# First loads of a two-layer graph network kernel on two DMA queues, small loads joined, first splits divided anew

**Trace summary.** The page is one execution under the profiler, slowest core; times in us unless marked ns, Lnnn a source line. Parts: engine busy times, 40 slices in busy tenths (PEclk is TensorE's granted clock), DMA queues, the critical chain, the costliest instruction groups (busy, mean ns, idle before and its releaser), DMA issues.

```text
span 543.2 us, 10642 instructions
## 1 busy us (share of the span) xinstructions
PE 531.9 (98%) x3637; PEld 490.4 (90%) x3637; DVE 351.8 (65%) x1058; ACT 311.0 (57%) x786; POOL 212.1 (39%) x228
## 2 busy tenths in 40 slices
PE   7899999999999999999999999999999999999996
PEld 6878999989899898999989899898998989899896
DVE  4774675757667485675757667475675757657546
ACT  4555655566555746655566554756655566564542
POOL 2866318072360904408062270814509063271100
PEclk9999999999999999999999999999999999999998
DMA  8630060602507043070612507033070511600002
GB/s 275 226 140 1 30 244 0 238 36 65 206 0 270 0 137 133 11 259 0 214 56 60 211 0 270 0 124 146 0 270 0 192 79 50 222 1 40 1 1 78
DMA packets 15286, 58.23 MB, mean 107 GB/s; under 512 B 1952, under 2 KB 2720, under 8 KB 13472
## 3 DMA queue, kind: packets, MB, share of 16 engines
q1 hardware_dynamic: 15264, 57.94, 29.5%
HBM read 49.55 MB, written 8.39 MB: 107 GB/s over the span
## 4 chain that ended last, share of the span: by engine, by line
PE 92%; DVE 4%; DMA 2%; ACT 1%; issue 1%; SPq 1%; DVEq 0%
PE bank_a L181 16%; PE bank_a L182 16%; PE bank_a L180 16%; PE bank_b L180 14%; PE bank_b L182 14%; PE bank_b L181 14%; DMA y<-in_xT 2%; PE bank_b L273 1%; PE bank_b L274 1%; DVE x L744 0%; DVE v L737 0%; DVE xT_lo L676 0%; DVE stats L748 0%; DVE x_lo L676 0%; DVE stats L787 0%
## 5 line engine op out<-in xcount | busy, mean ns | idle before, releaser
L900 POOL TENSOR_TENSOR adj_lo<-adj_raw,adj_hi 128x512 fp32r<-128x512 f32 x56 | 70.8, 1298 | 264.2 <-ACT adj_hi L486 264.2
L676 DVE TENSOR_TENSOR x_lo<-bank_a,x_hi 128x512 fp32r<-128x512 f32 x62 | 42.8, 691 | 67.7 <-ACT bank_a L576 67.7
L180 PE MATMUL bank_b<-h_hi,adj_hi 128*128 128x256 f32 (+1 forms) x256 | 71.7, 280 | 2.2 <-DVE h_lo L676 2.2
L551 ACT ACTIVATE std<-moments,eps_col 128x1 f32<-128x1 f32 x64 | 18.9, 295 | 92.4 <-DVE moments L757 92.4
L182 PE MATMUL bank_b<-h_hi,adj_lo 128*128 128x256 f32 (+1 forms) x256 | 71.5, 279 | 0.0
L181 PE MATMUL bank_b<-h_lo,adj_hi 128*128 128x256 f32 (+1 forms) x256 | 71.5, 279 | 0.0
L182 PE MATMUL bank_b<-s_hi,adj_lo 128*128 128x256 f32 x232 | 64.1, 276 | 0.0
L180 PE MATMUL bank_b<-s_hi,adj_hi 128*128 128x256 f32 x232 | 64.0, 276 | 0.0
L181 PE MATMUL bank_b<-s_lo,adj_hi 128*128 128x256 f32 x232 | 64.0, 276 | 0.0
L574 ACT ACTIVATE x_hi<-bank_a,b_col 128x512 fp32r<-128x512 f32 x62 | 42.4, 684 | 21.4 <-PE bank_a L182 20.2
L882 POOL TENSOR_TENSOR x1b<-x,b_all 128x256 f32<-128x256 f32 x64 | 46.0, 754 | 17.2 <-DVE x L744 17.2
(11 more groups left out here) (145 smaller groups left out, 1653.8 us busy)
## 6 DMA issues: line engine op xcount, KB each, us to landing
adj_raw<-in_adjT SPq DMA_DIRECT2D x30, 512.0 KB, 5.4
adj_rows<-in_adj SPq DMA_DIRECT2D x14, 1024.0 KB, 9.4
x_raw<-in_x SPq DMA_DIRECT2D x15, 512.0 KB, 7.4
out_y<-y SPq DMA_DIRECT2D x15, 512.0 KB, 2.9
xT_raw<-in_xT SPq DMA_DIRECT2D x14, 512.0 KB, 6.5
w_raw<-in_w SPq DMA_DIRECT2D x4, 256.0 KB, 10.2
adj_rows<-in_adjT SPq DMA_DIRECT2D x2, 512.0 KB, 10.1
xT_raw<-in_xT SPq DMA_DIRECT2D x2, 256.0 KB, 3.6
```

The costliest lines, as they stand in the source:

```text
L180: pe.matmul(acc, st[0], mv[0], start=start, stop=False)
L551: act.activation(std1[:, j:j + 1], moments1[:, j, 1:2], ACT.Sqrt, bias=eps_col[:, :]).then_inc(std1_ready, 1)
L676: return dve.tensor_tensor(lo, full, hi.bitcast(F32), ALU.subtract)
L900: pool.tensor_tensor(adj_lo[:, s, k, :], raw[:, k, :], adj_hi[:, s, k, :].bitcast(F32), ALU.subtract).then_inc(adj_split, 1)
```

**Starting point.**

| what | value |
|---|---|
| time, median of 3 | 545.93 us (545.26 to 547.8) |
| the profiled execution's own time | 545.0 us |
| its span | 543.2 us |
| PE busy | 531.9 us, 98% of the span |
| VectorE (DVE) busy | 351.8 us, 65% |
| ScalarE (ACT) busy | 311.0 us, 57% |
| GpSimd (POOL) busy | 212.1 us, 39% |
| mean DMA rate | 107 GB/s |

**Computes.**

```python
# layer 0
h = x @ W0 + b0
x1 = layernorm(x + (adj @ h) / adj.sum(-1))
# layer 1
s = relu(adj @ (x1 @ W1) + b1)
s = relu(adj @ (s @ W2) + b2)
out = layernorm(x1 + adj @ (s @ W3) + b3)
```

**Patch.** SyncE and ScalarE each issue a part of the first loads, so there are two queues. ScalarE's queue gets w0, the low half of adj, x, the low half of the second graph's adj and its x; SyncE's gets xT in one load, the high half of adj, the biases, the second graph's xT and the high half of its adj, then W1 to W3 in one load. b0 and b3 are one load, b1 and b2 another. Of adj's first splits GpSimd keeps one (tile 1) and VectorE takes three; GpSimd takes the lo split of the second graph's xT, VectorE that of W1. ScalarE splits h(0) ahead of adj's first tile, and PE's products are put in another order. The loop is unchanged, as is what is computed.

```diff
@@ -211,27 +215,14 @@
                 return slice(half * n // 2, (half + 1) * n // 2)
 
             sp.sem_inc(rows_ready, 2 * T)
-            sp.dma_start(w_raw[:, 0, :, :], w0).then_inc(w_loaded[0], DMA)
-            for half in range(2):
-                tiles = half_of(half, T)
-                sp.dma_start(xT_raw[:, tiles, :], xT[0, :, tiles, :]).then_inc(xT0_loaded[half], DMA)
-
-            for half in range(2):
-                tiles = half_of(half, T)
-                sp.dma_start(adj_raw[:, tiles, :], adjT[0, :, tiles, :]).then_inc(adj_loaded[half], DMA)
-            sp.dma_start(x_raw[:, :, :], x[0]).then_inc(x_loaded, DMA)
-            sp.dma_start(b0_all[:, :], b0.partition_broadcast(P)).then_inc(b_loaded[0], DMA)
-            sp.dma_start(xT1_raw[:, :, :], xT[1]).then_inc(xT_loaded, DMA)
-            for half in range(2):
-                tiles = half_of(half, T)
-                sp.dma_start(adj1_raw[:, tiles, :], adjT[1, :, tiles, :]).then_inc(adj1_loaded[half], DMA)
-            sp.dma_start(w_raw[:, 1, :, :], w1).then_inc(w_loaded[1], DMA)
-            sp.dma_start(x1_raw[:, :, :], x[1]).then_inc(x1_loaded, DMA)
-            sp.dma_start(b3_all[:, :], b3.partition_broadcast(P)).then_inc(b_loaded[3], DMA)
-            sp.dma_start(w_raw[:, 2, :, :], w2).then_inc(w_loaded[2], DMA)
-            sp.dma_start(b1_col[:, :], b1).then_inc(b_loaded[1], DMA)
-            sp.dma_start(b2_col[:, :], b2).then_inc(b_loaded[2], DMA)
-            sp.dma_start(w_raw[:, 3, :, :], w3).then_inc(w_loaded[3], DMA)
+            sp.dma_start(xT_raw[:, :, :], xT[0]).then_inc(xT_loaded, DMA)
+            high = half_of(1, T)
+            sp.dma_start(adj_raw[:, high, :], adjT[0, :, high, :]).then_inc(adj_loaded[1], DMA)
+            sp.dma_start(b03_all[:, :], b03.partition_broadcast(P)).then_inc(b03_loaded, DMA)
+            sp.dma_start(xT1_raw[:, :, :], xT[1]).then_inc(xT1_loaded, DMA)
+            sp.dma_start(adj1_raw[:, high, :], adjT[1, :, high, :]).then_inc(adj1_loaded[1], DMA)
+            sp.dma_start(w_raw[:, 1:4, :, :], w123).then_inc(w123_loaded, DMA)
+            sp.dma_start(b12_col[:, 0:2 * KF], b12).then_inc(b12_loaded, DMA)
 
             def load(i):
 
...
@@ -320,8 +311,8 @@
 
                 for k in range(T):
                     pe.wait_ge(h_split, max(k + 1, len(tiles)))
-                    if k % 2 == 0:
-                        pe.wait_ge(adj0_even_split, k // 2 + 1)
+                    if k == 1:
+                        pe.wait_ge(adj0_second_split, 1)
                     else:
                         pe.wait_ge(adj_split, k + 1)
                     for j in tiles:
...
@@ -448,17 +439,16 @@
             p0_first()
             pe.wait_ge(ones_set, 2 * T)
             p1_first(range(0, T // 2))
-            p1_first(range(T // 2, T))
-
+            for j in range(T // 2, T):
+                p1_first(range(j, j + 1))
+            p2_first(range(0, 1))
             p0(second, None, None, bank_a)
-            p2_first(range(0, 1))
+            p2_first(range(1, T))
             p1(second, range(0, 1))
-            p2_first(range(1, T))
-            p1(second, range(1, 2))
-            pe.wait_ge(w_split, 1)
+            pe.wait_ge(w1_split, 1)
             p3(FIRST)
-            p1(second, range(2, 3))
-            pe.wait_ge(w_split, 3)
+            p1(second, range(1, 3))
+            pe.wait_ge(w_split, 2)
             p4(FIRST)
             p1(second, range(3, T))
             with pe.Fori(0, TURNS - 1) as turn:
...
@@ -487,16 +477,19 @@
 
             def split_w(n):
 
-                act.wait_ge(w_loaded[n], DMA)
+                act.wait_ge(w123_loaded, DMA)
                 copy_hi(w_hi[:, n, :, :], w_raw[:, n, :, :]).then_inc(w_hi_ready, 1)
 
             def split_xT(nxt, half):
 
                 tiles = slice(half * T // 2, (half + 1) * T // 2)
-                if nxt is FIRST:
-                    act.wait_ge(xT0_loaded[half], DMA)
+                if nxt is second:
+                    act.wait_ge(xT1_loaded, DMA)
+                elif nxt is FIRST:
+                    act.wait_ge(xT_loaded, DMA)
                 else:
                     act.wait_ge(xT_loaded, at(nxt, DMA, 0))
+                if nxt is not FIRST:
                     act.wait_ge(p0_done, at(nxt, T, 0))
                 raw = xT1_raw if nxt is second else xT_raw
                 copy_hi(xT_hi[:, tiles, :], raw[:, tiles, :]).then_inc(xT_hi_ready, 1)
...
@@ -615,41 +608,46 @@
                     s2(new)
                     norm1(nxt, before(new, -2) if ahead else None)
 
+            low = slice(0, T // 2)
+            act.dma_start(w_raw[:, 0, :, :], w0).then_inc(w0_loaded, DMA)
+            act.dma_start(adj_raw[:, low, :], adjT[0, :, low, :]).then_inc(adj_loaded[0], DMA)
             act.wait_ge(eps_set, 1)
             act.activation(sqrt_eps[:, :], eps_col[:, :], ACT.Sqrt)
+            act.dma_start(x_raw[:, :, :], x[0]).then_inc(x_loaded, DMA)
+            act.dma_start(adj1_raw[:, low, :], adjT[1, :, low, :]).then_inc(adj1_loaded[0], DMA)
+            act.dma_start(x1_raw[:, :, :], x[1]).then_inc(x1_loaded, DMA)
             split_xT(FIRST, 0)
             split_xT(FIRST, 1)
+            h(FIRST, tiles=range(0, 1))
             split_adj(FIRST, 0)
-            h(FIRST, tiles=range(0, 1))
+            h(FIRST, tiles=range(1, 2))
             split_adj(FIRST, 1)
-            h(FIRST, tiles=range(1, 3))
+            h(FIRST, tiles=range(2, T))
             split_adj(FIRST, 2)
-            h(FIRST, tiles=range(3, T))
             split_adj(FIRST, 3)
+            split_adj(second, 0)
             split_xT(second, 0)
+            std_1(FIRST, 0)
             split_xT(second, 1)
-            split_adj(second, 0)
-            std_1(FIRST, 0)
+            x1_split_hi(FIRST, 0)
+            std_1(FIRST, 1)
             split_adj(second, 1)
+            x1_split_hi(FIRST, 1)
+            std_1(FIRST, 2)
             split_adj(second, 2)
-            std_1(FIRST, 1)
+            h(second, bank_a, range(0, 2))
+            x1_split_hi(FIRST, 2)
+            std_1(FIRST, 3)
             split_adj(second, 3)
-            h(second, bank_a, range(0, 1))
-            x1_split_hi(FIRST, 0)
-            h(second, bank_a, range(1, T))
-            std_1(FIRST, 2)
-            x1_split_hi(FIRST, 1)
+            h(second, bank_a, range(2, T))
+            x1_split_hi(FIRST, 3)
             split_w(1)
-            std_1(FIRST, 3)
-            x1_split_hi(FIRST, 2)
-            x1_split_hi(FIRST, 3)
-            norm1(second, None, range(0, 1))
             g(FIRST, 0)
             g(FIRST, 1)
+            norm1(second, None, range(0, 1))
             split_w(2)
             split_w(3)
-            act.wait_ge(b_loaded[1], DMA)
-            act.wait_ge(b_loaded[2], DMA)
+            act.wait_ge(b12_loaded, DMA)
             x2(FIRST, 0)
             x2(FIRST, 1)
             third = before(second, -1)
...
@@ -681,10 +679,15 @@
                 raw = xT1_raw if nxt is second else xT_raw
                 sub_hi(xT_lo[:, tiles, :], raw[:, tiles, :], xT_hi[:, tiles, :]).then_inc(xT_split, 1)
 
-            def split_adj0(k):
+            def split_adj0(k, counts=1):
 
                 dve.wait_ge(adj_hi_ready, k + 1)
-                sub_hi(adj_lo[:, 0, k, :], adj_raw[:, k, :], adj_hi[:, 0, k, :]).then_inc(adj_split, 2)
+                sub_hi(adj_lo[:, 0, k, :], adj_raw[:, k, :], adj_hi[:, 0, k, :]).then_inc(adj_split, counts)
+
+            def split_w1():
+
+                dve.wait_ge(w_hi_ready, 1)
+                sub_hi(w_lo[:, 1, :, :], w_raw[:, 1, :, :], w_hi[:, 1, :, :]).then_inc(w1_split, 1)
 
             def join(bank, half):
 
...
@@ -820,21 +823,20 @@
                 dve.memset(h_hi[:, j, F:F + ONES].bitcast(F32), 1.0).then_inc(ones_set, 1)
                 dve.memset(h_lo[:, j, F:F + ONES].bitcast(F32), 0.0).then_inc(ones_set, 1)
 
-            dve.wait_ge(w_loaded[0], DMA)
+            dve.wait_ge(w0_loaded, DMA)
             dve.tensor_copy(w_hi[:, 0, :, :], w_raw[:, 0, :, :]).then_inc(w0_hi_ready, 1)
             dve.wait_ge(w0_hi_ready, 1)
             sub_hi(w_lo[:, 0, :, :], w_raw[:, 0, :, :], w_hi[:, 0, :, :]).then_inc(w0_split, 1)
             split_xT(FIRST, 0)
             split_xT(FIRST, 1)
-            h(FIRST, tiles=range(0, 2))
-            split_adj0(1)
-            h(FIRST, tiles=range(2, T))
+            h(FIRST, tiles=range(0, 1))
+            split_adj0(0)
+            h(FIRST, tiles=range(1, T))
+            split_adj0(2, counts=2)
             split_adj0(3)
-            split_xT(second, 0)
-            split_xT(second, 1)
-            norm1(FIRST, range(0, 3))
+            norm1(FIRST)
             h(second, bank_a)
-            norm1(FIRST, range(3, T + 2))
+            split_w1()
             norm1(second, range(0, 1))
             g(FIRST, 0)
             g(FIRST, 1)
...
@@ -887,6 +889,13 @@
                 pool.tensor_tensor(w_lo[:, n, :, :], w_raw[:, n, :, :], w_hi[:, n, :, :].bitcast(F32),
```

(60 more changed lines are left out.)

**Outcome.** The kernel now needs 0.65% more time.

The changed kernel is slower: 549.72 us median of 6 runs (548.18 to 550.11), against 546.04 us for the kernel before beside it. The ratio is 1.0065, 95% interval 1.0049 to 1.008. In a second measurement beside later experiments it was 548.55 us against 545.59 us, ratio 1.0058 (1.0037 to 1.008).

A forecast was written before the change was run, and what follows sets the result against it. The prediction took PE, busy for 98% of the span, to bound the kernel, with only the first 40 us movable. Its terms, -1.5 - 0.5 + 1.3 - 1.4 - 0.7 - 0.9 = -3.7 us, gave 542.2 us, range 540.6 to 544.4.

The forecast's parts named there:

- The wait for g_lo remains.: Ahead of p3 on PE: the wait for g's lo split stays as before, with no term in the sum.
- two tiles of p1 between p3 and p4, instead of one, hide x2's split: Ahead of p4 on PE: the longer run of products covers the 0.7 us wait for x2's split, -0.7 us.
- The front: First loads and splits: h(0) split ahead of adj, p1_first starting near 9.5 instead of 10.98 us, about -1.5 us.
- The new wait ahead of p2_first(0): PE before p2_first(0), now ahead of p0(second): some 4.1 us of chain against 2.9 us of products, +1.3 us.
- The clock: After the first wait: without a long idle the granted clock probably stays up, worth up to 1.7 us, counted as -0.5.
- waits up to p1_first: PE's start, ahead of p1_first: the first wait for h's split shrinks with two load queues, about -1.5 us.
- waits for x1's splits: Around p2_first: +1.3 us for a new first wait, -1.4 us as the other splits hide behind p0(second).
- slack downstream: Later in the prologue: queueing slack and the cleaner order of DVE give another -0.9 us.
- The way to the other side: Prologue: late xT, clock falling after warm-up and GpSimd delaying x1_lo give 547 us; slower by over 0.5% had chance 0.05.

**Why the prediction was wrong.**

**The main cause.** The change made PE's and VectorE's lists disagree. On PE it moved p1 of the second graph's tile 0 from amid p2 to behind it, and p1 of tile 1 from ahead of p3 to behind it. On VectorE it left the layer norm of tile 0 ahead of g's lo splits, and that of tile 1 ahead of x2's. VectorE works its list in order, so it waited for products that PE now did later (6.02 us idle for tile 1), with the splits that PE needed queued behind. PE waited 2.9 us for g_lo in place of 0.5, and 1.6 us for x2's in place of 0.7. In one profiled execution of the change the clock then fell to 0.57 for 3.6 us behind the longer of these waits, in another it did not. That the lists are the cause is shown from both sides. With only VectorE's list reordered, g's and x2's splits ahead of those norms, the kernel took 543.12 us, 0.47% less than the kernel before it, where the change took 0.65% more. With VectorE's list left and only p1 of tile 1 put back ahead of p3 on PE, it took 545.2 us, beside 548.55 us for the change on the same chip; p1 of tile 0 stayed behind p2 there, and a wait of 1.4 us for g_lo remained. Moving g's splits alone gave 546.28 us, x2's alone 546.27 us, so both halves count. The loads on two queues are no part of the loss: with the loads and first splits of the change and all lists behind p1_first as in the kernel before, it took 544.54 us. Nor are W1's split on VectorE and GpSimd's list: both were left as the change has them in the kernel that took 543.12 us.

By the Trainium skill, "PSUM — Partial Sum Buffer", section "Engine vs sequencer instructions", the queues of ScalarE, VectorE and GpSimd are strict first in, first out. The trace agrees: g's hi parts lay ready at 28.5 us while VectorE stood idle until 29.33 us.

**The step that failed: "The wait for g_lo remains."** The prediction put nothing at this wait and gave no reason. It amounts to taking g_lo to be ready a fixed time after p2's last product, as before. That held only while p1 of tile 0 was done ahead of p2's end, so that the norm on VectorE was out of the way. Measured, the wait grew by 2.3 us (from 0.54 to 2.86): VectorE began g's splits at 30.75 us in both kernels, though the products of g were done at 30.2 us before and at 27.9 us after the change.

**The step beside it: two tiles of p1 between p3 and p4, instead of one, hide x2's split, -0.7 us.** More products between do cover ScalarE's and VectorE's time, but the first of these products was the one that VectorE waited for before the split. The wait grew by 0.9 us instead. With VectorE's list reordered it went to zero for x2, and what was left was 0.34 us for W2's split. With the norm behind the split the term would have been -0.4 us, of the right sign and about half the size.

**The front was sized well.** p1_first was forecast to start near 9.5 us and started at 9.42, from 10.98 before, and the clock stayed at 1.00 through it, where it had been 0.56. But this was counted as gain at the end. With the front alone changed and everything behind it left, the kernel took 544.54 us, 1.2 us below the 545.77 us of the kernel before beside it: p1_first ended 2.4 us sooner, and PE idled 2.81 us at the next split, where it had been 0.85. About half of what the front gained reached the end.

**The new wait ahead of p2_first(0)** was forecast at 1.3 us and was 1.84 us. (The forecast's own figures, 4.1 us less 2.9, make 1.2.) What was longer is again a list, ScalarE's: the square root for x1's first tile stood behind the split of the second graph's xT, for which ScalarE waited until 14.25 us. The variance was ready at 14.18 us and the root began at 14.79:

```profile
14.25 0.63 ACT L476 ACTIVATE xT_hi<-y 128x512 fp32r<-128x512 f32 x1 [1.22 <-DMA y<-in_xT]
14.79 0.28 ACT L544 ACTIVATE std<-moments,eps_col 128x1 f32<-128x1 f32 x1
```

In the kernel before it began 0.04 us after the variance. This is read from the trace; no run put it right alone.

**The clock.** It was counted as a gain of 0.5 us. The change took away one long idle stretch (2.2 us) and made two (1.8 and 2.9 us), and in the profiled execution the clock was at 0.56 and 0.57 for 3.7 and 3.6 us behind them. Filling the first of them with products of zeros left the kernel at 547.91 us and settles nothing, as the clock was up behind this wait in an execution without zeros too. With VectorE's list reordered and products of zeros in the first wait, the wait for g_lo was 0.60 us and all stretches of the prologue ran at 1.00 in the profiled execution. So the slow stretches came with the long waits, but not always.

**The terms side by side**, forecast and then measured on the two profiled executions (545.0 us before, 548.71 us after):

| term | forecast | measured |
|---|---|---|
| waits up to p1_first | -1.5 | -1.4 |
| clock | -0.5 | +1.5 |
| waits for x1's splits | +1.3 - 1.4 | +0.5 |
| wait for g_lo | 0 | +2.3 |
| wait for x2's split | -0.7 | +0.9 |
| slack downstream | -0.9 | none found |
| sum | -3.7 | +3.8 |

The two spans differ by 3.6 us.

**The -0.9 us of "slack downstream"** had no row behind it and hid that the stretch behind 29 us had not been followed step by step. The change was 0.9 us ahead at 29.3 us and 3.8 us behind at the start of p5.

**The way to the other side** that the prediction named was xT landing over 1 us late, the clock falling after the warm-up and GpSimd's longer list delaying x1's splits. In the profiled execution it did not come: xT's split began 0.56 us later, PE idled for 1.1 us after the warm-up, where it had been 0.6, and p0 ran at full pace (24 products in 3.2 us). GpSimd stood idle for 0.68 us when it took up x1's first split. The lists that mattered were VectorE's and, for the first wait, ScalarE's. But a slow p0 does occur with this front: in three of the nine profiled executions that have it, p0's products took 4.7 to 5.0 us, and in a fourth 3.7 us. The wait ahead of them doesn't tell these apart: it was 0.6 to 1.0 us in the three, and 0.7 to 1.5 us where p0 ran at full pace.

**What stays open.** How much of the change's loss is clock in the mean of its executions is not settled. In one profiled execution there were two slow stretches (548.71 us), in another with the same waits for g_lo and x2 none (546.67 us). Nor is it known how often p0 runs at half pace in the change and in the kernel before, of which one execution was profiled, with p0 at full pace. The reordered list gained 6.6 us over the first measurement of the change and 5.4 us over the second, where 5 were forecast. Nor was it tried to put p0(second) back ahead of p2_first(0).

**What to carry to other kernels.**

When products are moved on PE, go down the lists of the engines behind it: each entry that waits for a moved product now holds everything queued behind it, also what doesn't depend on it. A sooner start is worth only what the next wait lets through, so follow the chain past the stage that was made faster before counting its gain. If an in-order engine shows a long idle time for something off PE's path (here 6.02 us) while PE waits for that same engine, the order of its list is the first suspect.

**What was unexpected of the hardware.**

The same idle time of PE let the clock fall in one execution and not in another. The unedited change had a wait of 2.86 us for g_lo in both profiled executions; behind it the granted clock from 32.1 to 35.7 us was 0.57 in one and 1.00 in the other. Behind the first wait, 1.84 and 1.76 us, it was 0.56 and 1.00. Two stretches of 3.7 and 3.6 us at these levels lose 3.1 us, and a wait of 1.03 us for x1's split, which only the faster execution had, gives a third of it back. The times, 548.71 and 546.67 us, differ by the 2.0 us that are left, over a third of a per cent with no change in the code. By the Trainium skill, "TensorE: Matmul & The Clock Gate", section "What's actually happening", how many matmuls run slow at a kernel's start varies from run to run for one kernel. The traces here agree: p0's 24 products, alike in all these kernels, took 3.2 us in the profiled execution of the change and 4.8 us in that of the kernel with VectorE's list reordered, and the clock had the like spread in the middle of the prologue. The record of the granted clock has 1.00 from 5 to 9 us in both, so at the start of a trace the pace of the products tells what that record doesn't.
